# Splitting the shared weights ahead of the last attention, with two row buffers, a reordered middle, a shared block inside the expert loop and a split shared down-projection

**Profiler page.** The page is one execution under the profiler, slowest core; times in us unless marked ns, Lnnn a source line. Parts: engine busy times, 40 slices in busy tenths (PEclk is TensorE's granted clock), DMA queues, the critical chain, the costliest instruction groups (busy, mean ns, idle before and its releaser), DMA issues.

```text
span 276.2 us, 3972 instructions
## 1 busy us (share of the span) xinstructions
PE 246.1 (89%) x1115; PEld 147.3 (53%) x1115; DVE 170.5 (62%) x442; ACT 96.8 (35%) x190; POOL 143.1 (52%) x183
## 2 busy tenths in 40 slices
PE   7889698989688999694799997599999999999992
PEld 2334584657355769453558884245454456744440
DVE  0366899855978388856527710376767663156765
ACT  2295215532674253331646110254444532100000
POOL 3049992993277799871854710056777677100000
PEclk9999999999999999998999999999999999999999
DMA  4950960598029800996120735769999940499434
GB/s 116 344 189 26 353 118 1 172 267 171 0 74 230 218 23 9 252 198 198 61 103 18 259 85 95 85 126 195 175 187 173 203 143 24 128 345 323 155 115 152
DMA packets 52084, 42.19 MB, mean 153 GB/s; under 512 B 30302, under 2 KB 42079, under 8 KB 52064
## 3 DMA queue, kind: packets, MB, share of 16 engines
q1 hardware_dynamic: 35808, 26.70, 33.6%
q0 software_dynamic: 9808, 14.95, 24.4%
q10 hardware_dynamic: 6448, 0.29, 2.4%
HBM read 29.14 MB, written 14.88 MB: 159 GB/s over the span
## 4 chain that ended last, share of the span: by engine, by line
PE 55%; POOL 15%; DVE 9%; DMA 9%; issue 5%; ACT 4%; ACTq 2%; SPq 0%; DVEq 0%; POOLq 0%
PE bank L1122 11%; PE bank L1090 10%; PE bank L1138 6%; POOL rows_x L409 5%; PE bank L1071 5%; DMA x_sb<-x_dram 5%; PE bank L1073 5%; PE bank L1072 5%; PE bank L906 3%; POOL xtl_sb L419 3%; DMA rows_x<-xs_sb,slot_i 3%; DVE stat L637 2%; PE bank L930 2%; PE bank L918 2%; PE bank L1129 2%
## 5 line engine op out<-in xcount | busy, mean ns | idle before, releaser
L456 POOL DMA_INDIRECT pairs_y<-ye_sb,dest_i x39 | 38.4, 985 | 37.4 <-DVE dest_i L858 28.1
L1122 PE MATMUL bank<-w_sb,xs_sb 128*128 x156 | 39.9, 379 | 0.5 <-issue 0.5
L409 POOL DMA_INDIRECT rows_x<-xs_sb,slot_i x32 | 31.7, 992 | 10.3 <-issue 8.9
L994 PE MATMUL bank<-ptl_sb,xth_sb 128*128 128x512 f32 (+1 forms) x72 | 28.7, 398 | 2.7 <-DVE x_sb L751 2.1
L1090 PE MATMUL bank<-sw_sb,sh_all 128*128 128x512 f32 x64 | 29.9, 592 | 0.0
L863 DVE TENSOR_TENSOR he_sb<-ge_sb,bank 128x256 bf16<-128x256 f32 x39 | 16.3, 421 | 21.0 <-ACT ge_sb L592 20.7
L996 PE MATMUL bank<-pth_sb,xtl_sb 128*128 128x512 f32 (+1 forms) x72 | 26.5, 368 | 0.0
L995 PE MATMUL bank<-pth_sb,xth_sb 128*128 128x512 f32 (+1 forms) x72 | 26.4, 367 | 0.0
L592 ACT ACTIVATE ge_sb<-bank 128x256 f32<-128x256 f32 x39 | 14.8, 383 | 32.2 <-PE bank L1122 23.8
L1138 PE MATMUL bank<-w_sb,het_sb 128*128 x78 | 23.3, 380 | 1.1 <-DVE het_sb L868 1.1
L419 POOL TENSOR_TENSOR xtl_sb<-xt_sb,xth_sb 128x512 fp32r<-128x512 f32 x16 | 20.2, 1277 | 2.5 <-ACT xth_sb L535 2.5
(11 more groups left out here) (175 smaller groups left out, 498.5 us busy)
## 6 DMA issues: line engine op xcount, KB each, us to landing
x_sb<-x_dram SPq DMA_DIRECT2D x4, 1024.0 KB, 8.0
xt_sb<-x_t_dram SPq DMA_DIRECT2D x4, 1024.0 KB, 5.4
w_sb<-w_t_dram POOLq DMA_DIRECT2D x8, 512.0 KB, 10.9
w_sb<-pairs_y SPq DMA_DIRECT2D x16, 256.0 KB, 5.9
out_dram<-x_sb SPq DMA_DIRECT2D x16, 256.0 KB, 2.0
ctx_sb<-ctx_t_dram SPq DMA_DIRECT2D x4, 512.0 KB, 5.4
w_sb<-w_t_dram POOLq DMA_DIRECT2D x8, 256.0 KB, 11.8
rows_x<-wqk_sb SPq DMA_DIRECT2D x8, 136.0 KB
```

The source lines that it names most:

```text
L409: pool.indirect_dma_start(out=rows_x, out_offset=bass.IndirectOffsetOnAxis(ap=slot_i[:, k, b * T + t:b * T + t + 1], axis=0), in_=rows_sb[ ...
L456: pool.indirect_dma_start(out=pairs_y, out_offset=bass.IndirectOffsetOnAxis(ap=dest_i[:, i:i + 1], axis=0), in_=ye_sb[:, i % YRING, :], in ...
L994: nc.tensor.matmul(O[t % 2][:, m], xth_sb[:, c, cols], ptl_sb[:, c, m], start=(c == 0), stop=False)
L1122: mm = nc.tensor.matmul(HE[r][:, :], xet_sb[:, i % RING, c, :], w13_sb[:, bass.ds(experts[i], 1), c, :], start=(c == 0), stop=(c == NC - 1))
```

**Timings so far.**

| | before |
|---|---|
| time, median of 3 runs (lowest to highest) | 279.39 us (278.94 to 280.66) |
| the profiled execution: its time, its span | 277.92 us, 276.2 us |
| busy: TensorE, VectorE, GpSimd, ScalarE | 246.1, 170.5, 143.1, 96.8 us |
| granted TensorE clock, mean | 0.992 of full speed |
| TensorE busy from 102 to 127 us and from 127 to 140 us | 18.69 of 25, 10.38 of 13 us |
| last row of the last batch sent by GpSimd; first transposing load issued | 159.06 us; 162.21 us |
| first matmul of the expert loop, last scatter of it | 169.80 us, 234.9 us |
| first gather issued behind the loop (16 in all, 2.1 to 8.2 us to land) | 237.1 us |

**Reference program.**

```python
query = einsum('bnc,dc->bnd', ctx, Wq) + bq ; key = einsum('bnc,dc->bnd', ctx, Wk) + bk
attention = softmax(einsum('bnd,bmd->bnm', query, key), axis=-1)
x = x + einsum('bln,bmn->blm', layernorm(x), attention)

xt = layernorm(x).reshape(-1, 512)
scores = sigmoid(xt @ gate.T) ; _, sel = top_k(scores + expert_bias, 2)
routed = xt[token_idx] * scores_sorted[:, None]          # pairs sorted by expert
for e in range(8):                                      # in bf16
    h = silu(xb @ w1[e].T) * (xb @ w3[e].T)
    out_r += where(expert_ids == e, h @ w2[e].T, 0)
hs = silu(xt @ shared_w1.T) * (xt @ shared_w3.T)          # shared expert, float32
out = (hs @ shared_w2.T).at[token_idx].add(out_r)
x = x + out
```

**Change tried.** The shared up weights get a place of their own (memory that the weights of experts 4 and 5 take over later), are loaded before the last batch's input, and are split by ScalarE and VectorE ahead of the last attention; before, they were loaded into `xt_sb` and split behind it. The normalised rows alternate between two buffers, the second in the place of the weights of experts 6 and 7, so those load late. The shift of `x_sb` by the mean moves from GpSimd to ScalarE. Both projections of a batch come ahead of the transposes; the gates of the two batches before the last one move behind the attention that they stood in, and the ten warming matmuls are gone. One more block of the shared up-projection (24 matmuls, the seventh) goes into the first three steps of the expert loop, and a part of the eighth into its last steps. The shared hidden values and down weights are split into high and low parts, so the down-projection of a group is six fp32r matmuls for two float32 ones, four groups ahead of the sums instead of one.

```diff
-        xn_sb = sb("xn_sb", [P, T, N])
-        xs_sb = sb("xs_sb", [P, TOPK, T, ROW], BF16)
         zc_sb = sb("zc_sb", [P, L])
         sg1_sb = sb("sg1_sb", [P, L])
+        with ExitStack() as stage_w:
+            w_front = stage_w.enter_context(nc.sbuf_tensor("w_front", [P, E // 2, NC, HID], F32))
+            sw13_sb = stage_w.enter_context(nc.sbuf_tensor("sw13_sb", [P, NC, 2 * HID], F32))
+            xnb_sb = stage_w.enter_context(nc.sbuf_tensor("xnb_sb", [P, T, N], F32))
...
+        row_of = [xnb_sb, xn_sb, xnb_sb, xn_sb]
...
-        AHEAD = 1
+        AHEAD = 4
...
-            sp.wait_ge(xlo_ready, T * B)
-            sp.dma_start(sw13_sb, sw13_t.rearrange("(c p) n -> p c n", p=P)).then_inc(sw_in, 16)
+                if b == 2:
+                    sp.dma_start(sw13_sb[:, :, :], sw13_t.rearrange("(c p) n -> p c n", p=P)).then_inc(sw_in, 16)
...
-            def shift_x(b):
-                pool.wait_ge(ln1_ready, b + 1)
-                for t in range(T):
-                    g = b * T + t
-                    nc.gpsimd.tensor_scalar(x_sb[:, g, :], x_sb[:, g, :], shift1[:, g:g + 1], 1.0,
-                                            ALU.add, ALU.mult).then_inc(xshift_ready, 1)
...
+            send_rows(0, 0, 2)
+            normalise(3)
+            rstds(3, var1, var1_ready, rstd1, rstd1_ready)
+            shifts(3)
+            send_rows(0, 2, T)
+            x_lo(3, 0, T)
+            rstds(2, var2, var2_ready, rstd2, rstd2_ready)
+            pool.wait_ge(swlo_ready, NC)
+            load_experts(4, 6)
+            scale_rows(1)
+            send_rows(1)
+            rstds(3, var2, var2_ready, rstd2, rstd2_ready)
+            pool.wait_ge(proj_done, 2 * B)
+            nc.gpsimd.memset(zeros, 0.0).then_inc(zeros_made, 1)
+            scale_rows(2)
+            send_rows(2)
+            for i in range(2):
+                pool.wait_ge(tr_done[i], used(group_x(B - 2), T - 2 + i))
+            pool.wait_ge(xs0_pool, T // 2 * (B - 1))
+            pool.wait_ge(xs0_act, T // 2 * (B - 1))
+            pool.wait_ge(xs1_act, T * (B - 1))
+            load_experts(6, E)
+            scale_rows(3)
+            send_rows(3)
...
+            def shift_x(b, lo, hi):
+                act.wait_ge(ln1_ready, b + 1)
+                for t in range(lo, hi):
+                    g = b * T + t
+                    nc.scalar.activation(x_sb[:, g, :], x_sb[:, g, :], ACT.Identity,
+                                         bias=shift1[:, g:g + 1]).then_inc(xshift_ready, 1)
             def w_hi():
                 act.wait_ge(sw_in, 16)
+                act.wait_ge(proj_done, 2 * B)
+                act.wait_ge(e_done, G)
...
+                exps(j + 1)
+                shift_x(j, 0, 2)
+                if j == B - 2:
+                    scale_rows(0, 0, 1)
                 if j >= 1:
...
+                    x_out(j - 1, 0, 2)
+                if j == B - 2:
+                    scale_rows(0, 1, 2)
                 if j >= 1:
+                    x_out(j - 1, 2, T)
+                x_hi(j + 1, 0, 1)
+                shift_x(j, 2, T)
+                if j == B - 2:
+                    w_hi()
+                if 1 <= j < B - 2:
                     gate_exp(j - 1)
...
+                x_hi(j + 1, 1, 2)
+                if j == B - 2:
+                    scale_rows(0, 2, T)
+                x_hi(j + 1, 2, T - 1)
+            p_out(B - 1, 0, T)
+            x_hi(B - 1, T - 1, T)
+            gate_exp(B - 3)
+            shift_x(B - 1, 0, T)
+            scale_rows(B - 3, 0, T)
+            x_out(B - 2, 0, T)
+            gate_exp(B - 2)
+            x_out(B - 1, 0, 2)
+            scale_rows(B - 2, 0, 2)
+            x_out(B - 1, 2, T)
+            scale_rows(B - 2, 2, T)
...
+            def shared_hi(lo, hi):
+                for n in range(lo, hi):
+                    act.wait_ge(product_ready, n + 1)
+                    nc.scalar.activation(shh_sb[:, n // HC, n % HC, :], sg_sb[n % 2], ACT.Copy).then_inc(shh_ready, 1)
...
-                if b >= 1:
+                if b >= 2:
                     for i in range(2):
-                        dve.wait_ge(tr_done[i], used(group_x(b - 1), T - 1))
-                    dve.wait_ge(xs0_pool, T // 2 * b)
-                    dve.wait_ge(xs0_act, T // 2 * b)
-                    dve.wait_ge(xs1_act, T * b)
+                        dve.wait_ge(tr_done[i], used(group_x(b - 2), T - 2 + i))
+                    dve.wait_ge(xs0_pool, T // 2 * (b - 1))
+                    dve.wait_ge(xs0_act, T // 2 * (b - 1))
+                    dve.wait_ge(xs1_act, T * (b - 1))
...
+            w_lo(0, NC)
             x1(B - 2, 2, 3)
             p_out(B - 1, 0, T)
             x1(B - 2, 3, T)
+            top2(B - 3)
+            x1(B - 1, 0, 1)
             positions(B - 3)
-            x1(B - 1, 0, 1)
             ln2(B - 2)
             x1(B - 1, 1, 2)
-            x_out(B - 2, 0, T)
+            x_out(B - 2, 0, 2)
             x1(B - 1, 2, 3)
-            w_lo(0, 2)
+            x_out(B - 2, 2, T)
+            x1(B - 1, 3, T)
+            ln2(B - 1)
             top2(B - 2)
-            x1(B - 1, 3, T)
-            w_lo(2, NC)
+            x_out(B - 1, 0, 2)
+            positions(B - 2)
+            x_out(B - 1, 2, T)
...
+            def shared_lo(n):
+                dve.wait_ge(shh_ready, n + 1)
+                if n < SH_FIRST:
+                    dve.wait_ge(su_done, n // HC * HC + HC)
+                nc.vector.tensor_tensor(shl_sb[n // HC][:, n % HC, :], sg_sb[n % 2],
+                                        shh_sb[:, n // HC, n % HC, :].bitcast(F32), ALU.subtract).then_inc(sh_ready, 1)
...
+            for j in range(B - 1):
+                project(j + 1, 1 if j == 0 else 0, 2)
+                if j == 2:
+                    ranks(0)
+                p_transpose(j, 2, T)
+                energies(j + 1)
                 attend(j, 0)
                 if j >= 1:
                     x_transpose(j - 1, 0, 2)
...
                 if j >= 1:
                     x_transpose(j - 1, 2, T)
                 attend(j, 1, NC // 2, NC)
-                if j >= 1:
-                    gate(j - 1)
+                if j == 1:
+                    gate(0)
                 attend(j, 2)
-                if j >= 1:
-                    gate_turn(j - 1)
+                if j == 1:
+                    gate_turn(0)
                 p_transpose(j + 1, 0, 2 if j + 2 < B else T)
                 attend(j, 3)
-            keep_warm(10, S[2])
-            ranks(B - 3)
+            gate(B - 3)
             attend(B - 1, 0, half=0)
+            gate_turn(B - 3)
             attend(B - 1, 1, half=0)
             attend(B - 1, 0, half=1)
             attend(B - 1, 1, half=1)
-            attend(B - 1, 2, 0, NC // 2)
+            ranks(B - 3)
+            attend(B - 1, 2)
             x_transpose(B - 2, 0, 2)
-            attend(B - 1, 2, NC // 2, NC)
+            attend(B - 1, 3, 0, 2)
             x_transpose(B - 2, 2, T)
-            attend(B - 1, 3, 0, 1)
-            gate(B - 2)
-            attend(B - 1, 3, 1, NC - 1)
-            gate_turn(B - 2)
-            attend(B - 1, 3, NC - 1, NC)
+            attend(B - 1, 3, 2, NC)
...
-                    nc.tensor.matmul(SY[g % len(SY)][:, :], sh_sb[b][:, m, t * P:(t + 1) * P], sw2_sb[:, m, :],
-                                     start=(m == 0), stop=False)
+                    hi, lo = shh_sb[:, b, m, cols], shl_sb[b][:, m, cols]
+                    nc.tensor.matmul(SY[g % len(SY)][:, :], lo, sw2h_sb[:, m, :], start=(m == 0), stop=False)
+                    nc.tensor.matmul(SY[g % len(SY)][:, :], hi, sw2h_sb[:, m, :], start=False, stop=False)
+                    nc.tensor.matmul(SY[g % len(SY)][:, :], hi, sw2l_sb[:, m, :], start=False, stop=False)
...
-            shared_up(0, 0, 4)
+            shared_up(0, 0, 3)
+            gate(B - 2)
+            shared_up(0, 3, 4)
+            gate_turn(B - 2)
+            x_transpose(B - 1, 0, 2)
+            shared_up(0, 4, 2 * NC)
             ranks(B - 2)
-            shared_up(0, 4, 6)
-            x_transpose(B - 1, 0, 2)
-            shared_up(0, 6, 2 * NC)
+            shared_up(1, 0, 2)
             x_transpose(B - 1, 2, T)
-            shared_up(1, 0, 2)
+            shared_up(1, 2, 4)
             gate(B - 1)
-            shared_up(1, 2, 4)
+            shared_up(1, 4, 6)
             gate_turn(B - 1)
-            shared_up(1, 4, 2 * NC)
-            shared_up(2, 0, 2)
+            shared_up(1, 6, 2 * NC)
+            shared_up(2, 0, 4)
             ranks(B - 1)
-            shared_up(2, 2, 2 * NC)
-            for n in range(3, SH_FIRST):
+            shared_up(2, 4, 2 * NC)
+            shared_up(3)
+            for n in range(4, SH_FIRST):
                 shared_up(n)
...
-                    pe.wait_ge(sh_ready, SH_FIRST - 1)
+                    pe.wait_ge(product_ready, SH_FIRST - 1)
                 if i == 1:
-                    pe.wait_ge(sh_ready, SH_FIRST)
```

(123 more changed lines are left out.)

43 lines of the change are left out of this document (23 added, 20 removed).

**Forecast.** The prediction took TensorE to bound the kernel, 246 of 276 us busy. Its terms, -6.5 to the loop's start, +2.5 in the loop and -9.5 behind it, summed to -13.5 us: 266 us, range 261.5 to 273.

**After the run.** Change in run time: -3.1%.

The changed kernel takes 271.25 us (median of 4 runs, 270.27 to 271.39) against 279.73 us for the kernel before beside it. The ratio is 0.9688, with a 95% interval from 0.9649 to 0.9728: faster by 8.5 us, where 13.5 us were forecast. On a second chip the ratio was 0.9759 (0.9729 to 0.9788). The profiled execution took 271.29 us, with a span of 269.6 us.

The account below looks back on a forecast made before the run.

Parts of the forecast that it names:

- The first term: From the third attention to the expert loop: waits and warming matmuls removed, last rows out earlier; -6.5 us in the sum.
- a move to a time when ScalarE has room: Before the loop: splitting the shared weights earlier removes a TensorE wait of 4.1 us.
- the last rows go out 5 us earlier: Before the loop: the last batch's rows are sent about 5 us earlier, a condition for counting 5.5 to 7 us.
- no longer behind six expert loads: Before the loop: the second batch's scatter is freed from six expert loads, so the last rows leave about 5 us earlier.
- The loop's term: At the expert loop's start: a moved block of 5.5 us fills some 3 us of waits, so the loop costs 2.5 more.
- The tail's term: Behind the expert loop: cheaper down-projections and the moved block make the tail 9 to 10 us shorter, -9.5 in the sum.
- the moved block's 5.5 us would simply be gone there: Behind the expert loop: the 24 matmuls moved to the loop's start no longer cost their 5.5 us.
- The sixteen groups: Behind the expert loop: a group's period falls from 1.93 to about 1.45 us, limited by VectorE's sums, saving some 5 us.
- The way to a slower kernel: Before the loop: ScalarE's added work and late expert loads delay last rows or weights over 20 us; about 284 us, slower 0.04.

**Why the forecast had the direction and the range, but too large a gain.**

**The main cause of the gain is the tail, and in it the shared expert's down-projection in six fp32r matmuls a group instead of two float32 ones.** With the two float32 matmuls put back, all else as changed (the low part of the hidden values left out of the product), the kernel took 276.55 us, 0.9955 of the kernel before on the same chip (0.9917 to 0.9992); the changed kernel took 0.9688 where it was first timed, and 0.9759 on a second chip. The spans of the profiled executions differ by 5.1 us (274.7 against 269.6), 4.6 of it behind the loop's last down-projection. Six fp32r matmuls start 0.23 us apart, 1.37 us for a group; two float32 ones take 1.72 us. The period of a group, with the adding of the rows, fell from 1.93 to 1.61 us. The Trainium skill, page "FP8 and Floating Point Precision", section "TensorE Precision Notes", says that true float32 takes four passes through the array; the rows agree, with 0.86 us for one float32 matmul against 0.23 us for one of fp32r. With the seventh block of the shared up-projection put back behind the loop the span was 3.5 us longer, in an execution that also lost time to a lower clock (below). With one group ahead of the sums instead of four it was 1.3 us longer, which is within the scatter of that kernel's times (270.3 to 273.9 us). The parts overlap and their sum is not the gain.

**The forecast added three terms: -6.5 us to the loop's start, +2.5 in the loop, -9.5 behind it, in all -13.5. Read in the traces, they are -3.4 (its first matmul at 169.80, then 166.37 us), +3.5 (from there to the last down-projection 61.6, then 65.2 us) and -6.7 (from there to the end of the span 44.8, then 38.1 us).** In the two profiles this makes -6.6 us, in the timed medians -8.5; where the other 1.9 us arise no trace shows, as the profiled execution of the kernel before (277.92 us) was faster than all four timed beside the change. The range, 261.5 to 273 us, held the time; the point, 266, was 5.3 us too low.

**The first term failed at a step that the forecast left out: what the early load displaces.** It took the early load of the shared weights as a move to a time when ScalarE has room, and looked only at the stretch from the third attention on. That stretch gained more than forecast: 9.7 us (from 90.12 to 80.45, first matmul of the third attention to first matmul of the loop). But the load, 1 MB, stands ahead of the last batch's input in the same queue. The input took 19.0 us to land instead of 13.6; VectorE, which takes its statistics before it ranks the first batch, came 6.3 us later; TensorE stood 5.0 us before the ranks and then ran for 4 us at the lower clock level (granted 0.50). So the attention started 6.2 us later (85.92 against 79.68 us). That the early load is the reason is shown: with the load issued only when the input has landed, the input took 13.6 us again, the wait before the ranks is gone, and beside the changed kernel on one chip the time is 268.96 against 271.54 us, 2.6 us less. The Trainium skill, page "DMA: Bandwidth & Descriptors", section "Queues, rings and completion order", says that descriptors of a queue are consumed in ring order on each DMA engine; the later landing behind 1 MB agrees, though no run here separates the order in the queue from the sharing of the DMA engines.

**Why that fix returned 2.6 us and not all of the delay.** With the late load TensorE waits for the fourth energy matmul of that batch instead, 3.55 us in one trace where the changed kernel had 1.66, and 3.15 for 2.40 in the pair on one chip. That matmul waits for an exponential, and this for VectorE's maxima, which stand in its queue behind the low parts and the residual sums: VectorE is busy for 5.69 of the 6 us from 72 to 78 us in the first of these traces. The reordered projections bring TensorE to the energies sooner than VectorE can follow. That VectorE's order is the limit is read from the trace; no run changed it.

**The forecast that the last rows go out 5 us earlier missed mainly for the same reason.** They went out at 158.93 us, 0.1 us earlier than before, because their chain starts behind the late input. With the late load they went out 2.8 us earlier than in the changed kernel in one pair of traces and 4.3 us in the other. The forecast also took the second batch's scatters to stand no longer behind six expert loads; four still stand ahead of them on GpSimd (110.6 to 113.7 us), and the scatters began at 115.57 us, when VectorE had their slots, before the change at 113.79. Four more loads hold GpSimd for 3.0 us (144.4 to 147.4 us) between the scatters of the last two batches; no run moved them. The loop's start waited for these rows in the changed kernel (0.67 us on the transposing load), where before TensorE had come last.

**The loop's term was 1 us too small.** The forecast let the moved block of 24 matmuls (5.5 us) fill 3 of the 3.7 us that TensorE waited for VectorE's results at the loop's start. It filled one of the two waits, of 2.6 us; the other, of 1.1 us for a copy (`het_sb`), stayed as two of 0.6 us. That accounts for 3.0 of the 3.5 us; the rest was not traced to a cause. With the block put back behind the loop a wait of 2.46 us at the loop's start returned and the loop was 1.7 us shorter (63.4 against 65.2 us), but that is not the block's price. In that execution TensorE ran from 171 to 176 us at a mean granted clock of 0.66 (1.00 in the kernel before and in the changed one), and the same tiles there took 4.8 us for 3.0 before the change. Without that loss, by my estimate from these figures, the loop would have been some 3.5 us shorter than in the changed kernel and as long as before the change.

**The tail's term was 3 us too large, in the step that the moved block's 5.5 us would simply be gone there.** The sixteen groups saved what the forecast gave them, some 5 us: from the start of the first sum to the end of the last it took 24.5 us, before the change 29.8. The sums ran eleven periods at 1.61 us, at TensorE's pace, which the forecast had put at 1.58, and the last four at VectorE's own 1.33 us, put at 1.45. But the first sum came 11.1 us behind the loop's last down-projection, only 1.4 us less than the 12.5 before. Running four groups ahead puts five groups of 1.37 us in front of it where there were two of 1.72 us, and TensorE then still waited 0.6 us for the first gathered rows (in a second trace of the same kernel it did not wait, and the first sum came 10.4 us behind). That early work does not come back at the end: TensorE's last matmul ended at 261.2 us, before the change at 271.2, some 10 us earlier, but VectorE had sums left for 5.9 us behind it where it had had 2.6, and the last of them ended only 6.6 us earlier (267.1 for 273.7 us).

**The way to a slower kernel that the forecast named** was ScalarE's new work and the expert loads between the scatters making the last rows or weights 20 us late. The last rows went out no later than before, and TensorE stood 0.67 us for them at the loop's start; this did not come about.

**What to carry to other kernels.**

A load that is moved earlier has its price where it now stands: look at what is queued behind it, and who waits for that, before counting what it frees at its old place. In a stage that two engines share, look at which of them is the slower while both have work, and not only at the one that ends the stage. A block of independent matmuls is well put where TensorE waits for another engine's first result, and costs there what the wait does not cover: here 5.5 us of matmuls met a wait of 2.6 us.

**What the runs showed of the hardware that I had not expected.**

A wait of 5.0 us on TensorE was followed by a stretch at half the clock (0.50 from 78 to 82 us), in which six energy matmul records took 4.06 us where they took 2.84 us before the change. In the first run with the load issued behind the input it was at full speed from 72 to 78 us and fell later, behind a wait of 3.55 us: its mean from 78 to 90 us was 0.86, the changed kernel's 0.82. The length of a wait alone did not decide it: with the seventh block put back behind the loop, 2.46 us of waiting at the loop's start were followed by a stretch at a mean of 0.66 (171 to 176 us), while in the kernel before 2.59 us of waiting at the same point left the clock at 1.00.
